# Attention unrolled and rescheduled inside a transformer block on one core

### What is the reference?

```python
q, k, v = heads(x @ Wq + bq), heads(x @ Wk + bk), heads(x @ Wv + bv)     # x is layer-normed
attn = jnp.einsum('bqd,bkd->bqk', q, k) / np.sqrt(HD)
rel_bias_h = jnp.einsum('bhwc,hkc->bhwk', rq, Rh)      # rq is q as (batch*head, 32, 32, 32)
rel_bias_w = jnp.einsum('bhwc,wkc->bhwk', rq, Rw)
attn = attn + rel_bias_h[..., :, None] + rel_bias_w[..., None, :]
attn = jax.nn.softmax(attn, axis=-1)
out = jnp.einsum('bqk,bkd->bqd', attn, v)
return out @ Wp + bp
```

### What does the change do?

The loop over pairs of batches is gone: one flat list of steps covers all 32 units. In unit u the maxima of unit u+1 are computed, spread over slots 0 to 26, and q, k, v and the biases of unit u+2; `Q` has three buffers. `K` is split: `KA` (two buffers) holds the high and low parts, `KB` (one copy) the high part that meets the low part of q, and is copied from `KA` half by half. The bias products' operand `q_parts` is cut from the staging tile (two cuts each on ScalarE and VectorE, then 16 transfers) and no longer from `Q`; `Q` gets 12 transfers in place of 8. The adding up of the exponentials is done by GpSimd for all eight key tiles of a unit (28 additions in place of 20), and TensorE's product with ones runs over the sum alone (4 products in place of 12). The v bias and the copy into `V` go from VectorE to ScalarE, the reciprocal is cut in four, a set of bias products in two. The weights of q have a buffer of their own, k and v share one.

The core of the diff:

```diff
+Q_BUFS = 3
+PIECES_R = 4
+A, B = 0, 1
...
+def next_unit(u):
+    w = u + 2
+    g, even = w // HALVES, w % HALVES == 0
+    fresh = even and w % UNITS == 0 and u >= 0
+    at = []
+    if w >= ALL_UNITS:
+        return at
+    q_at = 4 if fresh else 0
+    if fresh:
+        b = w // UNITS
+        at += [(t, ("T", b, t)) for t in range(4)] + [(4, ("x", b, 1))]
+        at += [(8 + t, ("bn", b, 4 + t)) for t in range(4)] + [(12, ("ln", b, 1))]
+        at += [(14 + t, ("norm", b, 4 + t)) for t in range(4)] + [(15 + t, ("T", b, 4 + t)) for t in range(4)]
+    at += projection(q_at, "q", w)
+    at += [(q_at + 3, ("qdma", w)), (q_at + 3, ("qa", w)), (q_at + 4, ("qb", w)), (q_at + 5, ("qpdma", w))]
+    if even:
+        at += projection(9 if fresh else 5, "k", g, 0)
+        at += projection(19 if fresh else 9, "k", g, 1)
+        at += [(22 if fresh else 12, ("kdma", g)), (23 if fresh else 13, ("wv", g))]
+        b_at = (13, 16, 20, 24) if fresh else (13, 16, 20, 24)
+    else:
+        at += projection(5, "v", g, 0) + [(9, ("vt", g, 0))]
+        at += projection(10, "v", g, 1) + [(14, ("vt", g, 1))]
+        b_at = (12, 16, 20, 24)
+        if g + 1 < ALL_GROUPS:
+            at += [(4, ("wq", g + 1)), (13, ("wk", g + 1))]
+        if (u + 3) % UNITS == 0 and u + 3 < ALL_UNITS:
+            b = (u + 3) // UNITS
+            at += [(12, ("x", b, 0))]
+            at += [(17 + t, ("bn", b, t)) for t in range(4)] + [(21, ("ln", b, 0))]
+            at += [(23 + t, ("norm", b, t)) for t in range(4)]
+    for n, where in enumerate(b_at):
+        at += [(where, ("bpart", w, n)), (where + 1, ("b", w, n))]
+    return at
+def maxima(w):
+    return [(i * 28 // (2 * TILES), ("max", w, i)) for i in range(2 * TILES)] + [(28, ("nmc", w)), (29, ("nm", w))]
...
+def finish_unit(u):
+    at = [(2, ("take", u)), (4, ("den", u))]
+    at += [(5 + i, ("recip", u, i)) for i in range(PIECES_R)]
+    at += [(9, ("evac", u)), (10, ("onsplit", u))]
...
+def schedule():
+    steps = [("x", 0, 0), ("wstart",)]
...
+    steps += [("q", 0), ("qdma", 0), ("qa", 0), ("qb", 0), ("qpdma", 0), ("k", 0, 0)]
+    steps += [("bn", 0, 4 + t) for t in range(4)] + [("ln", 0, 1)] + [("norm", 0, 4 + t) for t in range(4)]
+    steps += [("T", 0, 4 + t) for t in range(4)]
+    steps += [("k", 0, 1), ("kdma", 0), ("kb", 0, 0), ("kb", 0, 1), ("wv", 0)]
+    for n in range(4):
+        steps += [("bpart", 0, n), ("b", 0, n)]
+    steps += [("q", 1), ("qdma", 1), ("qa", 1), ("qb", 1), ("qpdma", 1)]
...
+    steps += [("max", 0, i) for i in range(8)] + [("v", 0, 0), ("vt", 0, 0), ("v", 0, 1), ("vt", 0, 1)]
+    steps += [("wq", 1), ("wk", 1), ("xload", 0), ("wp", 0)]
+    for n in range(4):
+        steps += [("max", 0, i) for i in range(8 + 6 * n, 14 + 6 * n)] + [("bpart", 1, n), ("b", 1, n)]
+    steps += [("nmc", 0), ("nm", 0)]
+    for u in range(ALL_UNITS):
+        at = next_unit(u)
+        if u + 1 < ALL_UNITS:
+            at += maxima(u + 1)
         if u:
-            at[LAG] += [("take", u - 1), ("den", u - 1), ("evac", u - 1)]
-            at[LAG + 5] += [("onsplit", u - 1)]
-            for t in range(QT):
-                at[PROJ_AT + t].append(("proj", u - 1, t))
-        if u == UNITS:
-            at[18] += [("xstore", 0), ("xload", 1)]
...
-                at[12] += [("x", tb, 0)]
-                at[29] += [("ln", tb, 0)]
-                at[31] += [("norm", tb, 0)]
-        for i in range(4):
-            at[8 + i].append(("b", u + 1, i))
-        first = 13
-        for i in range(2 * TILES):
-            maxima[first + i * (28 - first) // (2 * TILES - 1)].append(("max", u + 1, i))
-        at[28].append(("nmc", u + 1))
-        at[29].append(("nm", u + 1))
-        at[30].append(("sumden", u))
-        steps += maxima[s][:1] + at[s] + maxima[s][1:]
-    u = BUNITS - 1
...
+        if u % HALVES == 0 and u:
+            at += [(0, ("kb", g, 1))]
+        if u % HALVES == 1 and g + 1 < ALL_GROUPS:
...
+            n = u * SLOTS + s
+            kt, j = divmod(s, HG)
+            steps.append(("slot", n))
+            steps += sorted((x for p, x in at if p == s), key=lambda x: rank.get(x[0], 4))
+            if kt:
+                steps.append(("sum", u, kt, j))
+            done = n - LAG - (HG - 1)
+            if done >= 0 and done % HG == 0:
+                steps.append(("pv", done // HG))
+    steps.append(("pv", ALL_UNITS * KT - 1))
+    last = sorted(finish_unit(ALL_UNITS - 1), key=lambda x: x[0])
+    return steps + [x for _, x in last]
...
-        K = sb("K", [P, 2, HG, 2, TOK], F32R)
-        Q = sb("Q", [P, HALVES, 2, HG, HALF], F32R)
+        KA = sb("KA", [P, 2, HG, TOK], F32R)
+        KB = sb("KB", [P, HG, TOK], F32R)
+        Q = sb("Q", [P, Q_BUFS, 2, HG, HALF], F32R)
         q_parts = sb("q_parts", [P, HG, HALF], BF16)
+        q_cut = sb("q_cut", [P, 4, HALF], BF16)
...
+                elif s[0] == "kb":
+                    g, half = s[1:]
+                    keys = slice(half * HALF, half * HALF + HALF)
+                    sp.wait_ge(k_moved, (g + 1) * K_DMAS * 16)
+                    if g:
+                        sp.wait_ge(s_full, (2 * g - 1) * SLOTS + (half + 1) * SLOTS // 2)
+                    sp.dma_start(KB[0:D, :, keys].bitcast(F32), KA[0:D, g % 2, :, keys].bitcast(F32)).then_inc(kb_moved[half], 16)
+                elif s[0] == "qdma":
+                    w = s[1]
+                    freed(sp, ("q", w))
+                    if w >= Q_BUFS:
+                        sp.wait_ge(s_full, (w - Q_BUFS + 1) * SLOTS)
+                    for j in range(HG):
+                        part = slice(j * D, j * D + D)
+                        hi, lo = staging[part, 0, 1].bitcast(F32), staging[part, 1, 1].bitcast(F32)
+                        sp.dma_start(Q[0:D, w % Q_BUFS, A, j].bitcast(F32), hi).then_inc(q_moved, 16)
+                        sp.dma_start(Q[D:2 * D, w % Q_BUFS, A, j].bitcast(F32), hi).then_inc(q_moved, 16)
+                        sp.dma_start(Q[0:D, w % Q_BUFS, B, j].bitcast(F32), lo).then_inc(q_moved, 16)
+                elif s[0] == "qpdma":
+                    w = s[1]
+                    sp.wait_ge(cut_hi, 2 * w + 2)
+                    sp.wait_ge(cut_done, 2 * w + 2)
+                    if w:
+                        sp.wait_ge(misc_full, MISC["b", w - 1, 3])
+                    for part in range(4):
...
-                    elif s[0] == "sum":
-                        u, kt = divmod(s[1], KT)
-                        for j in range(HG):
-                            gp.wait_ge(exp_done, r * BSLOTS + HG * s[1] + j + 1 + ST_BANKS)
-                            if kt > 1:
-                                gp.wait_ge(sum_done, (r * BUNITS + u) * SUMS + HG * (kt - 2) + j + 1)
-                            elif j == 0:
...
+                elif s[0] == "sum":
+                    u, kt, j = s[1:]
+                    n = (u * KT + kt) * HG + j
+                    gp.wait_ge(exp_done, n + 1)
+                    if kt > 1:
+                        gp.wait_ge(sum_done, SUM["sum", u, kt - 1, j])
+                    elif j == 0 and u:
+                        gp.wait_ge(misc_full, MISC["den", u - 1])
+                    nc.gpsimd.tensor_tensor(psum_acc[:, j, :], slot(n - HG) if kt == 1 else psum_acc[:, j, :], slot(n),
+                                            ALU.add).then_inc(sum_done, 1)
...
+                elif s[0] == "v":
+                    g, half = s[1:]
+                    act.wait_ge(misc_full, MISC[s])
+                    if half:
+                        act.wait_ge(misc_full, MISC["vt", g, 0])
+                    elif g:
+                        act.wait_ge(misc_full, MISC["vt", g - 1, 1])
+                    nc.scalar.activation(vT[:, :], misc_bank(s)[:, :], ACT.Identity,
+                                         bias=biases[:, 2, g % GROUPS:g % GROUPS + 1]).then_inc(free_act, 1)
+                elif s[0] == "vt":
+                    g, half = s[1:]
+                    act.wait_ge(misc_full, MISC[s])
+                    if g > 1:
+                        act.wait_ge(pv_done, (g - 1) * HALVES * KT)
+                    nc.scalar.activation(V[:, g % 2, 4 * half:4 * half + 4, :].rearrange("p t n -> p (t n)"),
+                                         misc_bank(s)[:, :], ACT.Copy).then_inc(free_act, 1)
+                elif s[0] == "qa":
+                    w = s[1]
+                    act.wait_ge(misc_hi, HI["q", w])
+                    if w:
+                        act.wait_ge(qp_moved, w * QP_DMAS * 16)
+                    nc.scalar.activation(q_cut[:, 0], staging[:, 0, 1].bitcast(F32), ACT.Copy).then_inc(cut_hi, 1)
+                elif s[0] == "qb":
+                    freed(act, ("q", s[1]))
+                    nc.scalar.activation(q_cut[:, 1], staging[:, 1, 1].bitcast(F32), ACT.Copy).then_inc(cut_hi, 1)
...
-                    elif s[0] in ("sumden", "den"):
-                        u = s[1]
-                        ps = misc_ps[MISC["sumden", u] % MISC_BANKS]
```

(223 more changed lines are left out.)

651 lines of the change are left out of this document (262 added, 389 removed).

### What did one profiled run look like?

The page is one execution under the profiler, slowest core; times in us unless marked ns, Lnnn a source line. Parts: engine busy times, 40 slices in busy tenths (PEclk is TensorE's granted clock), DMA queues, the critical chain, the costliest instruction groups (busy, mean ns, idle before and its releaser), DMA issues. The chain is left out here.

```text
span 3145.9 us, 42989 instructions
## 1 busy us (share of the span) xinstructions
PE 2763.9 (88%) x15271; PEld 2016.4 (64%) x15271; DVE 1609.4 (51%) x2292; ACT 1109.2 (35%) x1629; POOL 980.3 (31%) x604
## 2 busy tenths in 40 slices
PE   1699989899887998899988589999999899999998
PEld 1455555555544555555555378887888788878887
DVE  4457665666755657576675543333433443344333
ACT  1244444444443444444443132223222222232222
POOL 0145433444333444343443232221221122222222
PEclk9699999999998999999999799999999999999999
DMA  4211211211112111121111231102111211121110
GB/s 149 58 31 34 53 46 36 76 31 47 41 40 77 36 46 36 36 85 43 46 36 36 104 111 46 46 0 91 42 46 44 87 46 46 46 85 47 46 46 21
DMA packets 112065, 166.60 MB, mean 53 GB/s; under 512 B 9808, under 2 KB 85856, under 8 KB 110176
## 3 DMA queue, kind: packets, MB, share of 16 engines
q1 hardware_dynamic: 111840, 163.70, 17.6%
HBM read 106.05 MB, written 17.30 MB: 39 GB/s over the span
## 5 line engine op out<-in xcount | busy, mean ns | idle before, releaser
L497 ACT ACTIVATE PT<-bank 128x512 f32<-128x512 f32 x768 | 451.3, 597 | 678.8 <-PE bank L724 640.1
L433 POOL TENSOR_TENSOR psum_acc<-psum_acc,PT 128x512 f32<-128x512 f32 x384 | 492.3, 1286 | 369.7 <-ACT PT L497 369.4
L589 DVE TENSOR_REDUCE nm<-bank 128x1 f32<-128x512 f32 x800 | 530.6, 687 | 88.9 <-PE bank L708 87.8
L905 POOL TENSOR_TENSOR ws_lo<-raw,ws_hi 128x2304 fp32r<-128x2304 f32 x51 | 268.9, 5303 | 927.0 <-ACT ws_hi L929 927.0
L1106 PE MATMUL bank<-hT_hi,ws_hi 128*128 128x512 f32 x1152 | 451.3, 392 | 7.1 <-issue 4.4
L1106 PE MATMUL bank<-hT_hi,ws_lo 128*128 128x512 f32 x1152 | 452.4, 393 | 0.0
L1106 PE MATMUL bank<-hT_lo,ws_hi 128*128 128x512 f32 x1152 | 451.9, 392 | 0.0
L708 PE MATMUL bank<-K,Q 128*128 128x512 f32 x800 | 356.6, 456 | 81.0 <-DVE Q L584 38.4
L1063 DVE TENSOR_TENSOR hid<-bank,hid 128x512 f32<-128x512 f32 x192 | 132.4, 690 | 535.7 <-PE bank L1106 535.7
L723 PE MATMUL bank<-Q,K 128*128 128x512 f32 x768 | 333.7, 434 | 7.8 <-DMA Q<-nmT 5.3
L433 POOL TENSOR_TENSOR psum_acc<-PT 128x512 f32<-128x512 f32 x96 | 163.2, 1716 | 555.0 <-ACT PT L497 555.0
(11 more groups left out here) (124 smaller groups left out, 3838.9 us busy)
## 6 DMA issues: line engine op xcount, KB each, us to landing
raw<-in_gate SPq DMA_DIRECT2D x17, 1152.0 KB, 5.4
raw<-in_up SPq DMA_DIRECT2D x17, 1152.0 KB, 5.3
raw<-in_down SPq DMA_DIRECT2D x17, 1152.0 KB, 5.9
K<-staging SPq DMA_DIRECT2D x52, 256.0 KB, 4.4
Q<-staging SPq DMA_DIRECT2D x100, 128.0 KB, 2.4
w_hi<-w_split SPq DMA_DIRECT2D x42, 192.0 KB, 3.2
w_lo<-w_split SPq DMA_DIRECT2D x42, 192.0 KB, 3.4
xt<-in_x SPq DMA_DIRECT2D x10, 768.0 KB, 4.7
```

The source lines that it names most:

```text
L433: nc.gpsimd.tensor_tensor(psum_acc[:, j, :], slot(s[1] - 1) if kt == 1 else psum_acc[:, j, :], slot(s[1]), ALU.add).then_inc(sum_done, 1)
L497: nc.scalar.activation(PT[:, n % PT_BUFS, :], st_ps[n % ST_BANKS][:, :], ACT.Exp).then_inc(exp_done, 1)
L589: nc.vector.tensor_reduce(nm[:, i % 2, i // 2:i // 2 + 1], mx_ps[i % 2][:, :], AX.X, ALU.max, negate=True).then_inc(mx_done, 1)
L905: nc.gpsimd.tensor_tensor(ws_lo[:, c, m, :], raw[:, m, :], ws_hi[:, c, m, :].bitcast(F32), ALU.subtract).then_inc(ws_ready, 1)
```

### How long did it take before?

| | |
|---|---|
| time, median of 3 runs | 3152.31 us (3148.9 to 3153.07) |
| span of the profiled execution | 3145.9 us |
| TensorE busy | 2763.9 us (88%) |
| VectorE busy | 1609.4 us (51%) |
| ScalarE busy | 1109.2 us (35%) |
| GpSimd busy | 980.3 us (31%) |
| q pieces moved into `Q` by DMA | 100 transfers of 128 KB, 2.4 us from issue to landing |

### What was expected?

TensorE was taken as the bound. Gains of 55 (denominators), 72 (idle time) and 10 us (start) sum to 137, less 20 for q transfers: 117 net, so 3152 - 117 = 3035 us, range 2950 to 3105.

### Did it help?

Run time went up by 2.3%.

The changed kernel takes 3221.68 us (median of 4 runs, 3221.39 to 3227.7), the kernel before 3150.61 us beside it: 1.0231 times as long, with a 95% interval of 1.0216 to 1.0246. It is 71 us slower, where 117 us faster was forecast.

What follows compares the result with a forecast made beforehand.

Steps and rivals of the forecast that it cites:

- What bounds the kernel: In attention, TensorE was taken as the bound: busy 44.91 and 46.12 of 50 us in two stretches, VectorE about 32.
- The unit: Attention was taken as 32 units of 50.3 us each, filling about 160 to 1770 us.
- GpSimd's reserve: All 28 additions of a unit, 37.7 us, plus the split's 1.273, would fit about 46 us, with little spare.
- GpSimd as the limit: Additions all at 1.716 us, plus q waits, make a unit 51.3 us: 32 us more, 3184 us; any slowdown 0.09.
- The late transfers: Before the bias products, 28 q transfers at 0.49 us might make TensorE wait a microsecond or two; 20 us taken back.
- Half of the idle time saved: TensorE's hand-overs inside units: operands two units ahead and spread maxima would save 72 of about 145 us idle.
- 55 us of denominators saved: Removing TensorE's ones products over exponential tiles, 1.7 us a unit, would save 55 us over 32 units.
- 10 us at the start: The start of the kernel, now interleaved, might give 10 us.

### Why was the prediction wrong?

**The cause.** TensorE stands still for transfers that come too late. The change cuts the bias products' operand from the tile into which q is first written (the staging tile) and brings it to its rows by 16 transfers, issued behind 12 transfers of q into its own buffer, and in the units that make v behind a load of weights (two transfers) too. All leave one DMA queue, 0.63 to 0.67 us apart. In one such unit the operand was there 20.9 us after the first of the 12 was issued, and TensorE had been waiting for 5.6 us. Over the scores it waited 99.1 us for these transfers, 22 times 4.5 us, where the kernel before waited 33.0 us for the same operand. With the 16 transfers issued ahead of the 12, and nothing else changed, the wait fell to 9.1 us and the kernel took 3155.4 us in place of 3221.7. Each against the kernel before beside it (3147.4 and 3150.6), 8 us are lost in place of 71. With the first bias products two or three slots earlier the wait grew by 45 us and the time, of a single run, by 70.

**What bounds the kernel: right.** TensorE is busy 89% of the scores' stretch before and 81% after, and no other engine is above 64%. The fault lies in what was made of it.

**The unit: wrong.** The description of the kernel and the prediction took attention to have 32 units, of 50.3 us each. It has 24 (4 batches, 3 groups of heads, 2 halves): 768 score pairs are 24 times 32 slots, and a unit takes 67.5 us before, a slot 2.1 us. Sums read from totals did not suffer from it, but the comparison on which the transfers were priced did (nine slots as 13 us), as did GpSimd's reserve: 37.7 us of additions go into 67.5 us and not into 46. GpSimd as the limit, the prediction's strongest way to slower, did not happen: before its additions it idles 410 us in a stretch of 1250, and all of that ends with an exponential.

**The late transfers: the step that failed.** They were seen (28 transfers, one queue, between the q product and the bias products) and priced at a microsecond or two a unit, 15 us or more in all, with 20 us taken back. The wait is 4.5 us a unit, 99 us, 66 more than what stood there before. The term was mis-sized: 28 times 0.49 us is 13.7 us, and in the unit looked at 20.9 us went by. Its parts are 7.5 us for the 12 transfers, 1.2 for the weights' two, which the estimate left out, 10.8 for the 16, and 1.4 until the product starts. The 0.49 us was the issue of one load of weights; these transfers start 0.63 us apart and more. The cuts on ScalarE and VectorE cost nothing there. On the other side nine slots behind the q product are not 9 x 2.1 = 19 us at that place: TensorE stood at the bias products 15 us after the first transfer was issued.

This step made the kernel slower, but it is the smaller part of the miss. The forecast was 3035 us; with the transfers in the better order the kernel still took 3155.4 us, 120 us more. That is about what the two large gains of the sum (72 us of idle time and 55 us of denominators, judged below) were to bring.

**The clock behind a wait: missing.** In a wait of 5.57 us (678.6 to 684.1 us) the granted clock went from 1.00 to 0.50 for some 7 us, from 682 us to 689. Over the scores it is 0.91 and was 0.96. When the waits grew by 45 us, the same products took 21 us longer; with the 16 transfers first and 55 us less idle time, they took 8 us less. Here 45 us more of waiting came with 67 us more of time over the scores.

**Half of the idle time saved: wrong.** 72 us of 145 were to go, because operands are ready two units ahead and maxima are spread out. Idle time over the scores rose from 179 to 309 us. Beside the transfers, the minima of a unit are waited for 68.4 us in place of 28.3. Part of that is VectorE's subtraction ahead of the transpose: its 24 executions took 29.0 us in all, where 25 took 4.3 before, so some 25 of the 40 us by an estimate from these two sums (more on it at the end). Moving the transpose two slots on took 43 us off that wait and put 55 on the next one, with the time unchanged (3227.3 us); packing the maxima into 26 slots in place of 28 made a kernel of 3155.4 us take 3191.6. Being a unit ahead is no help where the last maximum and the first score that needs it are still five slots apart.

**55 us of denominators saved: wrong as time, right as work.** The removed products were 53.0 us of TensorE's busy time. But with half of them given to GpSimd in the kernel before, and nothing else, the time was 0.9997 times what it was (0.9981 to 1.0013). Of the 28.5 us removed, some 17 came back in other products that took longer, at a mean clock of 0.95 in place of 0.96, and 9 as a longer wait for the minima's transfer, which these products had filled. The other half was not tried alone. Busy time removed just ahead of a wait was no time here.

**10 us at the start: wrong.** The first score product starts at 146.6 us, 139.5 before.

**What was overlooked on the other side.** The kernel before prepares one unit that nobody uses, at the end of its loop: 800 maxima products where 768 are needed, 3600 bias products where 3456 are. The unrolled kernel drops it. That is in its lower busy time; what it was worth in time was not measured by itself.

**What is open.** With the transfers in the better order the kernel has 74 us less TensorE work over the scores than the kernel before, and takes the same time for them. Its largest waits are on VectorE, 69.5 us for the maxima and 65.5 for the minima, against 29.0 and 28.3 before. Of the 69.5 us, 39 are eight waits that each stand behind ScalarE's wait for the late transfers into `Q` (62.2 us in all), which keep the staging tile occupied; without them 30 us are left, as before. Of the minima's 37 us more, some 22 are the slower subtraction, again by an estimate from its executions (26.2 us in all against 4.3). Neither was isolated: no run gave the staging tile a second buffer, and none took additions from GpSimd beside the changed schedule.

### What carries over to other kernels?

Where the number of small transfers between a product and the one that needs it grows, count every transfer in that queue, the loads in between as well, at the pitch from start to start, and set the sum against the moment at which the consumer truly arrives; if it comes close, issue first what is needed first, and look at who waits for what is now issued last. Check the unit count against a number of instructions in the page before dividing anything by it. Work taken off the bounding engine counts only if the engine does not stand before a wait there: ask which wait the work was filling.

### What did the runs show of the hardware?

- VectorE's subtraction of two 128x16 tiles (`nm_min`, both operands in SBUF) took 174 ns in the median before the change and 1182 ns after it. In the changed kernel it runs while GpSimd adds. The two engines in one unit, and then in the last (VectorE first):

```profile
721.52 1.19 DVE L607 TENSOR_TENSOR nm_min<-nm 128x16 f32<-128x16 f32 x1
...
1782.39 6.71 DVE L607 TENSOR_TENSOR nm_min<-nm 128x16 f32<-128x16 f32 x1
```

```profile
718.95 4.95 POOL L436 TENSOR_TENSOR psum_acc<-psum_acc,PT 128x512 f32<-128x512 f32 x4 [2.07 <-ACT PT L520]
...
1769.20 19.88 POOL L436 TENSOR_TENSOR psum_acc<-psum_acc,PT 128x512 f32<-128x512 f32 x16
```

  The 1.19 us are about the length of one addition (1.28 us). In the last unit GpSimd did 16 additions without a gap, until 1789.08 us, and the subtraction lasted 6.71 us, until 1789.10: it ended when GpSimd paused. With 24 additions in the kernel before in place of 20 the median stayed at 174 ns; there GpSimd was done at 660.58 us in one unit, and the subtraction began at 660.71. The Trainium skill, page "SBUF — State Buffer", section "Who interferes with whom", says that a DVE instruction with two SBUF inputs contends with a GpSimd instruction that reads SBUF; the trace agrees, 174 against 1182 ns. No run here took the additions away beside the changed schedule.
- Transfers within SBUF were issued 0.63 us apart at 64 KB and 0.63 to 0.67 us apart at 32 KB, and landed 2.0 and 1.8 us after their issue (medians). The smaller ones were no cheaper for the queue.
